# Later residual reload and later second transposes at a row's turn, with the layer norms' normalisation on GpSimd

### Which function is being tuned?

```python
x = x + attention(layernorm(x), W_in, b_in, W_out, b_out)   # rope on q, k; causal softmax
x = x + ffn(layernorm(x), w_gate, w_up, w_down)

def layernorm(x): return (x - mean(x)) / sqrt(var(x) + 1e-5)

def ffn(x, wg, wu, wd):                                     # each linear: both operands FP4, blocks of 16
    h = silu(fp4_linear(x, wg)) * fp4_linear(x, wu)         # 256 -> 704
    return fp4_linear(h, wd)                                # 704 -> 256
```

### Which lines change?

Three things are changed at once. The reload of `resid` leaves the end of a row's last step, where SyncE waited for the row's three last stores, and goes into the first step of the next row, behind two `place` calls. In the turn's step the FFN's first tile has its second transposes (and what follows them in that tile) one slot later. In every layer norm GpSimd subtracts the mean and multiplies by the power right after it has taken the power, and VectorE no longer does; VectorE waits for GpSimd's result before it quantises (FFN) or before it overwrites the statistics (attention). The last row's first three steps, a loop before, are written out.

```diff
-for _kind, _at in (("ln", (-1, -1, -1, 0)), ("qx", ...), ("qh", ...)):
+for _kind, _at in (("ln", (-1, -1, -1)), ("qx", ...), ("qh", ...)):
...
-            with eng.Fori(0, G - 1) as g:
+            for g in range(G - 1):
                 one(Step(B - 1, g, True, False), Step(B - 1, g + 1, True, False))
...
                 for m in range(2):
-                    yield streams[m], s.nf, slot - FFN0[m]
+                    at = slot - FFN0[m]
+                    if m == 0 and s.turn and at >= HT_SLOT[0]:
+                        at = at - 1 if at > HT_SLOT[0] else HT_SLOT[0] - 1
+                    yield streams[m], s.nf, at
...
                 # SyncE, one(): after place(s.qkv(1), 1, 0) and place(s.qkv(1), 1, 1)
+                if s.ffn and s.g == 0:
+                    for c in range(1, 4):
+                        sp.wait_ge(mid_out[c], 16 * s.b)
+                    settle(sp)
+                    resid_load(s.b)
...
                 # SyncE, one(): end
                 if s.last:
                     mid_store(s, 3)
-                    for c in range(1, 4):
-                        sp.wait_ge(mid_out[c], 16 * (s.b + 1))
-                    settle(sp)
-                    resid_load((s.b + 1) % B)
...
                 # TensorE
-                if s.turn and s.ffn and slot == FFN0[0] + HT_SLOT[0]:
+                if s.turn and s.ffn and slot == FFN0[0] + HT_SLOT[0] + 1:
                     pe.wait_ge(ln_lo, LN_CHUNKS * (s.b + 2))
...
                 # VectorE, ln_stats
+                if not (isinstance(bn, int) and bn == k == 0):
+                    dve.wait_ge(ln_xn, LN_CHUNKS * bn + k)
-            def ln_norm(bn, k):
-                dve.wait_ge(ln_rstd, LN_CHUNKS * bn + k + 1)
-                for t in range(2):
-                    a = dve.tensor_scalar(xin[k][:, t, :], xin[k][:, t, :], mv[:, t, 0:1], rstd[:, t:t + 1], ALU.subtract, ALU.mult)
-                a.then_inc(ln_xn, 1)
...
                 # VectorE, ffn_chain
-                        else:
-                            dve.wait_ge(sig.rstd, f + 1)
-                            dve.tensor_scalar(st.xn, x, st.mv[:, 0:1], st.rstd, ALU.subtract, ALU.mult).then_inc(st.link, 1)
+                            if kind == "qx" and k == 0:
+                                dve.wait_ge(sig.rstd, 2 * f + 2)
...
                 # GpSimd, ln_power, behind the power
+                pool.wait_ge(ln_rstd, LN_CHUNKS * bn + k + 1)
+                settle(pool)
+                for t in range(2):
+                    a = pool.tensor_scalar(xin[k][:, t, :], xin[k][:, t, :], mv[:, t, 0:1], rstd[:, t:t + 1], ALU.subtract, ALU.mult)
+                a.then_inc(ln_xn, 1)
...
                 # GpSimd, ffn_piece, behind the power
+                    pool.wait_ge(sig.rstd, 2 * f + 1)
+                    settle(pool)
+                    pool.tensor_scalar(st.xn, st.xf, st.mv[:, 0:1], st.rstd, ALU.subtract, ALU.mult).then_inc(sig.rstd, 1)
```

More of the change, by code:

```diff
@@ L118 @@
 CHAIN = {}
-for _kind, _at in (("ln", (-1, -1, -1, 0)), ("qx", (0, 0, 0, 1, 1, 1, 2, 2, 2)), ("qh", (11, 11, 11, 12, 12, 12, 13, 13, 13))):
+for _kind, _at in (("ln", (-1, -1, -1)), ("qx", (0, 0, 0, 1, 1, 1, 2, 2, 2)), ("qh", (11, 11, 11, 12, 12, 12, 13, 13, 13))):
     for _k, _slot in enumerate(_at):
@@ L142 @@
 LN_CHUNKS = NT // 2
-LN_STAT, LN_NORM = (8, 9, 10, 11), (9, 10, 11, 12)
+LN_STAT = (8, 9, 10, 11)
 LN_SLOT = (14, 15, 16, 17)
@@ L1221, in _ @@
                 ln_stats(0, k)
-                ln_norm(0, k)
                 if k == 2:
@@ L1272, in ln @@
                 if s.turn:
-                    if slot in LN_NORM:
-                        ln_norm(s.b + 1, LN_NORM.index(slot))
                     if slot in LN_STAT:
```

### What does the profiler show before the change?

How to read it: one execution, slowest core, us unless ns; L and a number is a source line. 1 busy time by engine, 2 the same in 40 slices (tenths; PEclk the granted TensorE clock), 3 DMA queues, 4 the chain that set the end, 5 groups by cost and what they waited for, 6 DMA issues and landing times.

```text
span 3357.3 us, 74259 instructions
## 1 busy us (share of the span) xinstructions
PE 3038.2 (90%) x21796; PEld 2491.1 (74%) x21796; DVE 2508.5 (75%) x5094; ACT 1927.8 (57%) x4735; POOL 1734.9 (52%) x1932
## 2 busy tenths in 40 slices
PE   4999899998999899998999989999899998999976
PEld 3777677877777777776777777777777877777765
DVE  5666778787777867778677777778767787777787
ACT  3666565655666555665665555665555655665531
POOL 4555555564555554555455464555555564555531
PEclk7999899999999999999999999999999999999987
DMA  7434443433333433333433334333343333433300
GB/s 256 107 104 110 112 110 95 103 105 99 104 91 92 127 95 99 97 94 103 120 97 87 99 97 116 100 91 100 99 109 93 104 104 103 107 94 89 83 2 13
DMA packets 218918, 336.53 MB, mean 100 GB/s; under 512 B 55552, under 2 KB 96512, under 8 KB 218496
## 3 DMA queue, kind: packets, MB, share of 16 engines
q1 hardware_dynamic: 218496, 331.58, 36.3%
HBM read 105.92 MB, written 24.12 MB: 39 GB/s over the span
## 4 chain that ended last, share of the span: by engine, by line
PE 44%; DVE 28%; SPq 14%; issue 8%; DMA 4%; ACT 2%; POOL 1%; DVEq 0%; ACTq 0%; POOLq 0%
PE ps L817 8%; PE ps L692 7%; PE ps L800 7%; PE ps L694 6%; PE ps L693 6%; DVE rot L1091 6%; DVE nmax L1125 5%; SPq L547 4%; SPq L546 4%; SPq L545 4%; PE ps L784 4%; PE ps L785 4%; DVE qtmp L1050 2%; DVE qtmp L1054 2%; DVE h L1054 1%
## 5 line engine op out<-in xcount | busy, mean ns | idle before, releaser
L1309 POOL TENSOR_SCALAR arena<-arena,rinv 128x128 f32<-128x128 f32 (+7 forms) x1024 | 798.3, 780 | 1428.9 <-DVE rinv L1133 1428.0
L949 ACT ACTIVATE arena<-ps,nmax 128x128 f32<-128x128 f32 (+7 forms) x1024 | 767.5, 750 | 683.9 <-DVE nmax L1125 676.2
L1125 DVE TENSOR_REDUCE nmax<-ps 128x1 f32<-128x128 f32 (+7 forms) x1024 | 762.8, 746 | 397.7 <-PE ps L787 380.3
L974 ACT COPY arena<-ps 128x512 f32<-128x512 f32 (+3 forms) x1536 | 694.8, 485 | 445.8 <-PE ps L800 305.7
L800 PE MATMUL ps<-identf,arena 128*128 128x128 f32 x4608 | 688.5, 277 | 10.8 <-ACT arena L974 7.1
L784 PE MATMUL ps<-kh,qs 128*128 128x384 f32 (+5 forms) x1536 | 559.5, 365 | 103.0 <-ACT arena L949 60.7
L817 PE MATMUL ps<-arena,v 128*64 128x256 f32 (+1 forms) x5120 | 556.2, 364 | 0.1
L785 PE MATMUL ps<-kl,qs 128*128 128x384 f32 (+5 forms) x1536 | 528.5, 345 | 0.0
L800 PEld LDWEIGHTS ps<-identf,arena 128*128 128x128 f32 x4608 | 501.9, 143 | 13.6 <-POOL arena L1309 8.1
L817 PEld LDWEIGHTS ps<-arena,v 128*64 128x64 f32 x5120 | 346.0, 137 | 188.9 <-issue 34.2
L784 PEld LDWEIGHTS ps<-kh,qs 128*128 128x128 f32 x1536 | 296.0, 193 | 151.5 <-issue 106.3
(11 more groups left out here) (324 smaller groups left out, 5931.4 us busy)
## 6 DMA issues: line engine op xcount, KB each, us to landing
qs<-rot SPq DMA_DIRECT2D x1024, 64.0 KB, 2.0
kh<-rot SPq DMA_DIRECT2D x1024, 64.0 KB, 2.0
kl<-rot SPq DMA_DIRECT2D x1024, 64.0 KB, 2.0
w_in<-win_split SPq DMA_DIRECT2D x63, 512.0 KB, 3.8
w_v<-wv_split SPq DMA_DIRECT2D x32, 512.0 KB, 3.5
w_out<-wout_split SPq DMA_DIRECT2D x32, 512.0 KB, 3.6
resid<-in_x SPq DMA_DIRECT2D x8, 1024.0 KB, 5.7
mid<-resid SPq DMA_DIRECT2D x28, 256.0 KB, 3.4
```

Of the source, the lines that this page charges most:

```text
L949: act.activation(prob(u, 0, w).rearrange("p (c k) -> p c k", k=chunk), src, ACT.Exp, bias=nmax[:, u % STATS:u % STATS + 1], scale=1.0, acc ...
L974: act.copy(pt_dst(u, j0, nj), ps[:, 4 + tg % 2, 0:nj * P].rearrange("p (j q) -> p j q", q=P)).then_inc(pt_ok, 1)
L1125: dve.tensor_reduce(nmax[:, u % STATS:u % STATS + 1], ps[:, b0:b0 + w // chunk, 0:chunk], axis=AX.XY, op=ALU.max, negate=True).then_inc(ma ...
L1309: pool.tensor_scalar(pr, pr, rinv[:, u % STATS:u % STATS + 1], 1.0, ALU.mult, ALU.mult).then_inc(prob_ok, 1)
```

### How long did it take before?

| | |
|---|---|
| median of 3 runs | 3355.28 us (3349.82 to 3358.8) |
| the profiled execution's own time | 3359.43 us |
| its span | 3357.3 us |
| mean granted TensorE clock | 0.971 |
| busy: TensorE, VectorE, ScalarE, GpSimd | 3038.2, 2508.5, 1927.8, 1734.9 us |
| chain that ended last | PE 44%, DVE 28%, SyncE's queue 14% |
| one turn, stretch from 740 to 750 us, busy: PE, DVE, ACT, POOL | 7.79, 9.72, 5.14, 7.94 us |

### What was expected?

TensorE, busy 90% of the span, was taken as the bound. Turns, 30 us, and loop ends, 4 us, were cut to two thirds, 22 us; normalisation added 3 us of gain. Forecast 3330 us, range 3310 to 3352 us.

### What happened to the run time?

Run time went up by 0.69%.

The changed kernel took 3381.25 us (median of 6 runs, 3375.19 to 3386.49) against 3357.04 us before (6 runs, 3349.82 to 3367.38): a ratio of 1.0069, 95% interval 1.0049 to 1.0089. It is slower, by 0.7%.

The account below looks back on a forecast made before the run.

Parts of the forecast that it names:

- TensorE bounds the kernel, with idle time at the row turns: Whole kernel: TensorE is busy for 90% of the span and its idle time gathers at the row turns.
- The reload takes SyncE's wait out of its queue: 3.1 us a turn: Row turns: the later reload takes 5 us out of SyncE's queue, so TensorE's 1.8 and 1.3 us waits go.
- The later transposes save about 2 of 2.9 us a turn: FFN's second transposes at the turn: TensorE's 2.9 us wait for transposed input shrinks by about 2 us.
- Writing out the last row drops two loop ends, 4 us: Last row: writing it out removes two loop ends at 2.2 us each, 4 us.
- A third of the turn's gain comes back as other waits, 22 us stay: Turns and loop ends: part returns as other waits, VectorE and exponentials being close behind TensorE; two thirds, 22 us, kept.
- The normalisation frees VectorE of some 110 us, little of it on the path: Layer norms: VectorE loses 64 operations of about 0.95 us and as many of 0.8, little of it on the path.
- On GpSimd gain and loss roughly cancel in the turn's statistics slots: Turn's statistics slots: GpSimd, busy 7.94 of 10 us, gets 4.4 us more at about 0.55 us each; 3 us gain added.
- VectorE would wait little for the FFN's normalisation: FFN tiles: VectorE's wait appeared only in the slower case, about 0.9 us at each of 56 tiles.
- The strongest way to the slower side: GpSimd, held in order, delays rotary parts and probabilities and makes VectorE wait: 3375 us; slower by over 0.3% had 0.10.

### Why was the prediction wrong?

The main cause of the measured outcome is the length of one operation. GpSimd's normalisation of 128x256 elements, a subtraction and a multiplication with two values per partition, takes 1.22 us. The prediction estimated 0.55 us from GpSimd's multiplication of the probabilities, which has one value per partition and takes 0.48 us at that size. With both normalisations back on VectorE the kernel took 3317.69 us, with both on GpSimd 3381.25 us: they cost 63.6 us, while the rest of the change gained 41 us on the 3359.11 us of before. With GpSimd's operation on the attention's chunks alone cut to 0.48 to 0.51 us, everything else as changed, it took 3339.22 us. With the FFN's tiles alone on GpSimd, the same cut of the operation brought 3341.29 us down to 3300.64 us.

- **TensorE bounds the kernel, with idle time at the row turns.** This held outside the stretch that the change made worse. The waits that the prediction read at one turn were there at the others too, and with both normalisations on VectorE they are gone.
- **The reload takes SyncE's wait out of its queue: 3.1 us a turn.** Right in mechanism. With both normalisations on VectorE, TensorE's wait for `kl` fell from 26.9 us in six waits to 20.2 us in one, that for `w_in` from 8.2 to 1.5 us. The two are 13.4 us over the program, or 2.7 us at each of five turns, where the prediction counted six. The kernel with the reload and the last row written out, and nothing else, took 3340.54 us, 16 us below the runs of before beside it; the two were not told apart.
- **The later transposes save about 2 of 2.9 us a turn.** Right in kind, too small in size. All of the wait went, 18.1 us in six waits, and the slots behind it came sooner: undoing it alone cost 22.9 us (3317.69 to 3340.54 us), 3.8 us a turn.
- **Writing out the last row drops two loop ends, 4 us.** Not shown. The price came from a wait of 2.2 us in which TensorE waited for nothing that the profile shows. Waits of this kind before the same line were 11.3 us in 6 before and 15.1 us in 12 with the reload and the last row written out, so they did not fall; the part was not run by itself.
- **A third of the turn's gain comes back as other waits, 22 us stay.** Wrong in size. The prediction had added up 34 us before it took off the third, and with both normalisations on VectorE the runs show 41 us; in sum nothing came back. It had no term for TensorE's clock: with the waits gone TensorE's own busy time for the same instructions fell by 17.5 us, at a mean granted clock of 0.977 in place of 0.971.
- **The normalisation frees VectorE of some 110 us, little of it on the path.** VectorE's busy time fell by 70.5 us and not by 110 us. That its work mattered more than thought shows where GpSimd's operation is short: with the FFN's normalisation there at 0.48 us the kernel took 3300.64 us, 17 us less than with it on VectorE.
- **On GpSimd gain and loss roughly cancel in the turn's statistics slots.** This is the step that failed. At 1.22 us the eight operations take 9.8 us a turn and not 4.4 us. The prediction had read that GpSimd was busy 7.94 of 10 us there; with twice the expected load it was busy 20.70 of 21.4 us in slots 10 to 13, which had taken 12.8 us. Probabilities wait behind the normalisations, TensorE waits for the probabilities (3.6 us before, 55.9 us after), and its clock follows: in the stretch at 754 us TensorE was busy for 1.91 of 6.50 us, and the granted clock then stood at 0.60 and 0.57 in the two stretches behind it, down from 1.00, that is mostly at the lower of its two levels, 1.2 GHz. In the kernel before it stood at 1.00 in all four slots. VectorE stood still as well: it waited 57.2 us in 23 waits for GpSimd to normalise one chunk before it could finish the statistics of the next. The chunks alone on GpSimd cost 48.1 us.
- **VectorE would wait little for the FFN's normalisation.** This was left out of the sum and stood only in the way to the slower side. VectorE waited 42.6 us in 50 waits in the changed kernel, and with the FFN's part alone on GpSimd the kernel took 3341.29 us, 23.6 us above the one with both on VectorE. By the traces of these two kernels the loss is spread thin, at most 3.2 us in any step before the last row's last one, with about 5 us in that step and behind it.
- **The strongest way to the slower side** was GpSimd held by each power and normalisation, delaying probabilities and making VectorE wait, with 3375 us. That is what happened, by that mechanism; it had been given a chance of 0.10. That its time was so near is in part luck. It had put VectorE's waits at 0.9 us for each of 56 tiles and 1 us at each chunk, some 82 us, without saying how 82 us of waits come to 3375 us. Measured were 0.85 us in 50 waits for the tiles, near what it said, and 2.5 us in 23 waits for the chunks.

The Trainium skill's page "GPSIMD Engine Reference", section "Engine selection", says of elementwise work on GpSimd that "1-input is roughly line-rate", and both operations here have one tensor input. The traces agree roughly for the multiplication with one value per partition (0.48 us, against 0.40 us for VectorE's shortest normalisation of that size) and do not for the subtraction and multiplication with two (1.22 us); the measurement decides.

Open: whether the subtraction or the second value per partition makes the operation slow was not tried apart.

### What carries over to other kernels?

Take the price of an operation on GpSimd from a row with the same operations and the same kinds of operands, not only the same size: here two forms of one instruction differed by 2.5 times. Before work goes to an engine in a stretch where it is already four fifths busy, add the new work to that stretch alone and see whether it still fits, since an average of 52% over the span says nothing of it. In a change of several parts, put one back at a time: here a gain of 41 us lay hidden under a loss of 64 us.

### What did the runs show of the hardware?

GpSimd's tensor-scalar operation at 128x256 in float32 took 1.22 us with subtract, multiply and two values per partition (1221, 1222 and 1225 ns shortest, median and longest in 56 of the FFN's 64 tiles), and 0.48 us with one value and two multiplications (477, 478 and 479 ns in the same 56 tiles). Among the last row's eight other tiles single ones took up to 1.94 us in the first form and 0.79 us in the second. VectorE's own normalisation of that size spread from 0.40 to 1.38 us in the kernel before. In these rows GpSimd's length was steady in most tiles and went with the form.
